# Softmax attention with the exponentials as the stationary operand and 65 value columns moving

### What is the reference?

```python
B, S, D = x.shape          # 16, 2048, 1024; 16 heads of 64
q = (x @ Wq.T + bq).reshape(B, S, H, hd).transpose(0, 2, 1, 3)
k = (x @ Wk.T + bk).reshape(B, S, H, hd).transpose(0, 2, 1, 3)
v = (x @ Wv.T + bv).reshape(B, S, H, hd).transpose(0, 2, 1, 3)
q = _apply_rope(q, cos, sin)   # pairs: (xr*c - xi*s, xr*s + xi*c)
k = _apply_rope(k, cos, sin)
scores = softmax(einsum('bhqd,bhkd->bhqk', q, k) / sqrt(D), axis=-1)
out = einsum('bhqk,bhkd->bhqd', scores, v)
return out.transpose(0, 2, 1, 3).reshape(B, S, D) @ Wo.T
```

### What was edited?

The value matmul swaps its operands: 128x128 blocks of exponentials (4 per head) are stationary and 65 columns (64 values and a one) move, so a step has 8 matmuls of 65 columns in place of two of 512, and the result has tokens on its partitions. DVE takes 8 reciprocals per partition and multiplies out of PSUM in one instruction; PE then turns the 128x512 result back in 4 transposes and DVE copies it. The rotary swap is a DVE shuffle of bf16 in SBUF. The projections of k and of the first q group rotate over 4 PSUM halves instead of 2. v is smaller, so w_k keeps its place: its store and reload are gone, as is the second load of the bias of v.

```diff
-    v_sb = put(80, "v_sb", [128, NT, NCH, 192], BF16)
+    v_sb = put(96, "v_sb", [128, NT - 1, H, 66], BF16)
+    att = [sb("att0", [128, 4, 128], BF16), put(184, "att1", [128, 4, 128], BF16)]
+    v_l = sb("v_l", [128, H, 66], BF16)
...
-                sy.wait_ge(sm["wks"], V("wks", n))
                 sy.wait_ge(sm["pv"], V("pv", (s, NG * NCH * NT - 1)))
-                for hf in range(2):
-                    sy.dma_start(w_k[:, hf * 4:hf * 4 + 4, :], wks[:, hf * 4:hf * 4 + 4, :]
-                                 ).then_inc(sm[f"wr{hf}"], N(f"wr{hf}", n, 16))
...
+    def pe_att(t, s, i, bk):
+
+        t.wait_ge(sm["atm"], V("atm", (s, i)))
+        for b in range(4):
+            ins = t.transpose(turned(bk)[:, b * 128:(b + 1) * 128], att[i % 2][:, b, :], ident[:])
+        ins.then_inc(sm["atr"], N("atr", (s, i)))
...
         def values(i):
 
             qg, hp, kc = place_of(i)
+            if kc == 0 and i > 0:
+                t.wait_ge(sm["atm"], V("atm", (s, i // 16 - 1)))
             for hh in range(2):
-                if kc == 0 and i > 0:
-                    t.wait_ge(sm["nev"], V("nev", (s, i // 16 - 1, hh)))
-                ins = t.matmul(half[4 + hh], v_sb[:, kc, hp, hh * 64:hh * 64 + 128], e_sb[:, i % 4, hh * 512:(hh + 1) * 512],
-                               start=(kc == 0), stop=(kc == NT - 1))
+                for b in range(4):
+                    ins = t.matmul(half[4 + hh][:, b * 65:b * 65 + 65],
+                                   e_sb[:, i % 4, hh * 512 + b * 128:hh * 512 + b * 128 + 128],
+                                   v_of(kc)[:, 2 * hp + hh, 0:65], start=(kc == 0 and b == 0), stop=(kc == NT - 1),
+                                   skip_group_check=True)
             ins.then_inc(sm["pv"], N("pv", (s, i)))
...
-            if kc == 12 and qg + 1 < NG:
-                t.wait_ge(sm["qev"], V("qev", (s, "q", qg + 1, r)))
-                t.matmul(half[6], psw[:], raw[:, r % 2, :], start=True, stop=True
-                         ).then_inc(sm["qpm"], N("qpm", (s, "q", qg + 1, r)))
+            if kc == 10 and i > 16:
+                if qg + 1 < NG:
+                    t.wait_ge(sm["qev"], V("qev", (s, "q", qg + 1, r)))
+                elif r > 0 and (s == 0 or r < 5):
+                    t.wait_ge(sm["trd"], V("trd", (n, 1, r - 1) if s == 0 else (1, r - 1)))
+                pe_att(t, s, qg * 8 + r - 1, 6)
...
-    def dve_rotate(v, key, psem, bk, dst):
+    def dve_rotate(v, key, esem, dst):
 
         s, kind, g_, c = key
-        v.wait_ge(sm[psem], V(psem, key))
-        v.tensor_tensor(rt2[:, c % 2, :], half[bk], sin_t[:, g_ * 512:(g_ + 1) * 512], ALU.mult
-                        ).then_inc(sm["rope"], N("rope", (key, "t2")))
+        v.wait_ge(sm[esem], V(esem, key))
+        v.stream_shuffle(rt2[:, c % 2, :], raw[:, c % 2, :], PARTNER).then_inc(sm["rope"], N("rope", (key, "sh")))
+        v.wait_ge(sm["rope"], last("rope"))
+        v.tensor_tensor(rt2[:, c % 2, :], rt2[:, c % 2, :], sin_t[:, g_ * 512:(g_ + 1) * 512], ALU.mult
+                        ).then_inc(sm["rope"], N("rope"))
...
         def evict(i):
             v.wait_ge(sm["pv"], V("pv", (s, i * 16 + 15)))
-            if i > 0:
-                v.wait_ge(sm["nrm"], V("nrm", (s, i - 1)))
-            for hh in range(2):
-                v.tensor_copy(pv_x[:, hh, :], half[4 + hh]).then_inc(sm["nev"], N("nev", (s, i, hh)))
...
+            v.reciprocal(rs8[:], pv4[:, :, :, 64]).then_inc(sm["atm"], N("atm"))
+            v.wait_ge(sm["atm"], last("atm"))
+            v.tensor_tensor(att[i % 2][:].rearrange("p b (h d) -> p h b d", h=2), pv4[:, :, :, 0:64],
+                            rs8[:][:, :, :, None].broadcast_to([128, 2, 4, 64]), ALU.mult
+                            ).then_inc(sm["atm"], N("atm", (s, i)))
+
+        def put_back(i):
+            v.wait_ge(sm["atr"], V("atr", (s, i)))
+            v.tensor_copy(slot_q(s, i // 8)[:, i % 8, :], turned(7 if i == NG * NCH - 1 else 6)
+                          ).then_inc(sm["nrm"], N("nrm", (s, i)))
```

More of the change, by code:

```diff
@@ L52 @@
     "kev",
-    "pmm",
     "pt1",
@@ L56 @@
     "ones",
-    "wks", "wr0", "wr1",
     "vmm",
@@ L61 @@
     "qev",
-    "qpm",
     "st",
@@ L65 @@
     "pv",
-    "nev",
+    "atm",
+    "atr",
     "nrm",
@@ L136, in emit @@
     xs = nc.dram_tensor("xs", [NSEQ, S, D], F32, kind="Internal")
-    wks = nc.dram_tensor("wks", [128, NCH, D], BF16, kind="Internal")
     dr = {}
@@ L164, in emit @@
     ident = sb("ident", [128, 128], BF16)
-    psw = sb("psw", [128, 128], BF16)
     one1 = sb("one1", [128, 1])
@@ L199, in emit @@
     a_xe = put(176, "a_xe", [128, 2, D])
-    pv_x = put(184, "pv_x", [128, 2, 512])
-    pv_s = put(188, "pv_s", [128, 512])
     bv_bc = put(188, "bv_bc", [128, D], BF16)
@@ L209, in emit @@
     bk_c = sb("bk_c", [128, NCH])
+    rs8 = sb("rs8", [128, 2, 4])
     x_buf = [a_xt[:, 0, :], a_xt[:, 1, :], a_xe[:, 0, :], a_xe[:, 1, :]]
@@ L219, in emit @@
     tcs = sb("t_cs", [128, 2, 512], BF16)
-    sels = sb("t_sels", [128, NG, 128], BF16)
+    sels = sb("t_sels", [128, NG, 2, 128], BF16)
     frow = sb("t_frow", [1, 128])
@@ L308, in emit, with v_of, turned @@
     wide = [es.enter_context(nc.psum_tensor(f"wide{i}", [128, 2, 512], F32)) for i in range(2)]
-    bank = [es.enter_context(nc.psum_tensor(f"bank{i}", [128, 512], F32)) for i in range(4, 8)]
-    half = [wide[0][:, 0, :], wide[0][:, 1, :], wide[1][:, 0, :], wide[1][:, 1, :]] + [b[:] for b in bank]
+    pvw = es.enter_context(nc.psum_tensor("pvw", [128, 2, 512], F32))
+    bank = [es.enter_context(nc.psum_tensor(f"bank{i}", [128, 512], F32)) for i in range(6, 8)]
+    half = [wide[0][:, 0, :], wide[0][:, 1, :], wide[1][:, 0, :], wide[1][:, 1, :],
+            pvw[:, 0, :], pvw[:, 1, :]] + [b[:] for b in bank]
+    pv4 = pvw[:, :, 0:260].rearrange("p h (b d) -> p h b d", b=4)
+    def v_of(kc):
+        return v_sb[:, kc, :, :] if kc < NT - 1 else v_l[:]
+    def turned(bk):
+        return half[bk].bitcast(BF16)[:, 0:512]
     def flip(i):
@@ L325, in emit @@
     PH = ("a", "f", "b", "f")
+    PARTNER = [i ^ 1 for i in range(32)]
     def flip_at(s, ci):
@@ L352, in pool_init @@
         g.memset(ident[:], 0.0).then_inc(sm["const"], N("const"))
-        g.memset(psw[:], 0.0).then_inc(sm["const"], N("const"))
         g.memset(mask2[:], 1.0).then_inc(sm["const"], N("const"))
@@ L358, in pool_init @@
                         fill=1.0, base=0, pattern=[[-1, 128]], channel_multiplier=1)
[L360 to L364, removed]
         g.affine_select(out=mask2[:, 0:1], in_=mask2[:, 0:1], compare_op=ALU.is_ge,
@@ L368, in pool_init @@
         for b in range(NG):
[L369 to L372, removed]
+            for part in range(2):
+                s4 = sels[:, b, part, :].rearrange("p (h i two) -> p h i two", h=2, two=2)
+                for odd in range(2):
+                    g.affine_select(out=s4[:, :, :, odd], in_=s4[:, :, :, odd], compare_op=ALU.not_equal,
+                                    fill=-1.0 if part == 1 and odd == 0 else 1.0, base=-32 * b,
+                                    pattern=[[0, 2], [-1, 32]], channel_multiplier=1)
+        g.memset(v_sb[:, :, :, 64:65], 1.0)
+        g.memset(v_l[:, :, 64:65], 1.0)
         g.memset(one1[:], 1.0)
@@ L417, in pool_attn_a @@
         for s in range(NSEQ):
-            if s > 0:
-                g.wait_ge(sm["nrm"], V("nrm", (s - 1, NG * NCH - 1)))
-            g.dma_start(bv_bc[:], dr["abv"][0:1, :].partition_broadcast(128)).then_inc(sm["bv"], N("bv", (n, s), 16))
+            if s == 0:
+                g.dma_start(bv_bc[:], dr["abv"][0:1, :].partition_broadcast(128)).then_inc(sm["bv"], N("bv", n, 16))
             if s == 0:
@@ L434, in pool_attn_a @@
                 pool_cos(g, "kev", (s, "q", 0, c), c, 0)
[L435 to L438, removed]
             if s == 1:
                 g.wait_ge(sm["rdv"], V("rdv", (1, 0, "idx")))
+                g.memset(v_l[:, :, 64:65], 1.0).then_inc(sm["ones"], N("ones", s))
                 g.wait_ge(sm["vmm"], V("vmm", (s, NG * 8 - 1)))
@@ L646, in sp_attn_a @@
             load_kv(sy, 0, t)
-            if t == 8:
-                for hf in range(2):
-                    sy.wait_ge(sm[f"wk{hf}"], V(f"wk{hf}", n))
-                sy.dma_start(wks[:], w_k[:]).then_inc(sm["wks"], N("wks", n, 16))
         for s in range(NSEQ):
@@ L823, in pe_chunk @@
         key = (s, kind, g_, c)
-        prev = before_chunk(key, 2)
+        prev = before_chunk(key, 4)
         if prev and prev[1:3] in (("k", 0), ("k", 1), ("k", 2), ("k", 3), ("q", 0)):
@@ L829, in pe_chunk @@
                 t.wait_ge(sm[f"{wname}{cc // 4}"], V(f"{wname}{cc // 4}", n))
-            ins = t.matmul(half[c % 2], w[:, cc, c * 128:(c + 1) * 128], slot_x(s, g_)[:, cc, :],
+            ins = t.matmul(half[c % 4], w[:, cc, c * 128:(c + 1) * 128], slot_x(s, g_)[:, cc, :],
                            start=(cc == 0), stop=(cc == NCH - 1))
         ins.then_inc(sm["kmm"], N("kmm", key))
```

(76 more changed lines are left out.)

### Where does the old version spend its time?

The page is one execution under the profiler, slowest core; times in us unless marked ns, Lnnn a source line. Parts: engine busy times, 40 slices in busy tenths (PEclk is TensorE's granted clock), DMA queues, the critical chain, the costliest instruction groups (busy, mean ns, idle before and its releaser), DMA issues.

```text
span 3288.3 us, 48272 instructions; the slowest of 8 cores (3246.2 to 3288.3 us)
## 1 busy us (share of the span) xinstructions
PE 3104.3 (94%) x16066; PEld 1280.3 (39%) x16066; DVE 1455.0 (44%) x2180; ACT 1752.0 (53%) x2001; POOL 725.5 (22%) x838
## 2 busy tenths in 40 slices
PE   4899999997899999989999999899999989999999
PEld 2332222222432222223444444445544544444444
DVE  4735555565745455553322222156665543132222
ACT  4349999993429999986322222245545442232322
POOL 4500000001510000021323311233232432224111
PEclk9999999999999999999999999999999999999999
DMA  9200001114110000144543612511221535424111
GB/s 190 51 1 1 14 33 33 39 62 135 33 26 1 14 26 27 45 97 116 122 103 77 128 63 73 116 52 65 78 72 52 115 73 148 84 71 103 52 52 52
DMA packets 78990, 221.33 MB, mean 67 GB/s; under 512 B 13152, under 2 KB 17312, under 8 KB 78368
## 3 DMA queue, kind: packets, MB, share of 16 engines
q1 hardware_dynamic: 53824, 163.13, 15.0%
q0 software_dynamic: 24928, 55.11, 11.0%
HBM read 204.06 MB, written 69.21 MB: 83 GB/s over the span
## 4 chain that ended last, share of the span: by engine, by line
PE 74%; DVE 8%; ACT 7%; issue 5%; DMA 2%; POOL 1%; another core or an unknown queue 1%; SPq 0%; DVEq 0%; ACTq 0%; POOLq 0%
PE wide L1042 13%; PE wide L1021 13%; PE bank L946 11%; PE wide L936 7%; PE bank L1070 6%; PE wide L1091 6%; ACT e_sb L1599 5%; PE bank L1194 3%; PE bank L956 3%; PE bank L878 3%; PE bank L856 3%; PE bank L776 2%; DVE pv_x L1327 1%; DMA a_xt<-xin 1%
## 5 line engine op out<-in xcount | busy, mean ns | idle before, releaser
L1599 ACT ACTIVATE e_sb<-wide 128x1024 bf16<-128x1024 f32 x1024 | 1020.9, 1026 | 91.5 <-PE bank L946 37.0
L946 PE MATMUL bank<-e_sb,v_sb 128*128 128x512 bf16 x2048 | 621.0, 381 | 13.2 <-DVE pv_x L1327 9.9
L1021 PE MATMUL wide<-f_xnT,w1s 128*128 128x512 bf16 x2048 | 448.9, 380 | 5.4 <-ACT h_sb L1605 5.4
L1042 PE MATMUL wide<-h_sb,w2s 128*128 128x512 bf16 x2048 | 452.6, 379 | 0.0
L1605 ACT ACTIVATE h_sb<-wide,b1f 128x512 bf16<-128x512 f32 x256 | 175.7, 687 | 477.2 <-PE wide L1021 475.6
L936 PE MATMUL wide<-ring,k_sb 64*128 64x512 bf16 x2048 | 401.2, 388 | 20.4 <-ACT e_sb L1599 19.7
L462 POOL TENSOR_TENSOR rt<-raw,cos_t 128x512 bf16<-128x512 bf16 x128 | 146.7, 1151 | 866.4 <-DVE raw L1365 819.9
L1021 PEld LDWEIGHTS wide<-f_xnT,w1s 128*128 128x128 bf16 x2048 | 200.5, 98 | 248.8 <-issue 9.6
L1042 PEld LDWEIGHTS wide<-h_sb,w2s 128*128 128x128 bf16 x2048 | 198.7, 98 | 229.8
L936 PEld LDWEIGHTS wide<-ring,k_sb 64*128 64x128 bf16 x2048 | 102.0, 93 | 446.4 <-issue 446.4
L1632 ACT ACTIVATE rs_sb<-wide,b2f 128x512 bf16<-128x512 f32 x128 | 87.9, 687 | 327.5 <-PE wide L1042 297.7
(11 more groups left out here) (249 smaller groups left out, 3616.3 us busy)
## 6 DMA issues: line engine op xcount, KB each, us to landing
f_xt<-xs SPq DMA_DIRECT2D x64, 512.0 KB, 4.2
a_xt<-xin SPq DMA_DIRECT2D x48, 512.0 KB, 4.6
xs<-f_xt SPq DMA_DIRECT2D x32, 512.0 KB, 2.7
b_xt<-xs SPq DMA_DIRECT2D x32, 512.0 KB, 3.8
xs<-b_xt SPq DMA_DIRECT2D x32, 512.0 KB, 2.8
yout<-f_xt SPq DMA_DIRECT2D x32, 512.0 KB, 2.7
xs<-a_xt SPq DMA_DIRECT2D x28, 512.0 KB, 2.7
a_xe<-xin SPq DMA_DIRECT2D x16, 512.0 KB, 8.9
```

Source lines behind the costliest of these rows:

```text
L946: ins = t.matmul(half[4 + hh], v_sb[:, kc, hp, hh * 64:hh * 64 + 128], e_sb[:, i % 4, hh * 512:(hh + 1) * 512], start=(kc == 0), stop=(kc ...
L1021: ins = t.matmul(half[fc % 2], f.w1[s][:, c, fc * 128:(fc + 1) * 128], f.xnT[G % 2][:, c, :], start=(c == 0), stop=(c == NCH - 1))
L1042: ins = t.matmul(half[2 + jc % 2], f.w2[s][fc // 8][:, fc % 8, jc * 128:(jc + 1) * 128], f.h[:, fc, :], start=(fc == 0), stop=(fc == NFC - 1))
L1599: a.activation(e_sb[:, i % 4, :], wide[i % 2][:].rearrange("p a b -> p (a b)"), AF.Exp, scale=INV_SCALE_A).then_inc(sm["ex"], N("ex", (s, i)))
```

### How fast was the old version?

| what | us |
|---|---|
| time, median of 3 runs (lowest, highest) | 3308.74 (3296.11, 3626.22) |
| profiled execution: span of the slowest core (cores: 3246.2 to 3288.3) | 3288.3 |
| PE, ACT, DVE, POOL busy in it | 3104.3, 1752.0, 1455.0, 725.5 |
| first exponential's start to the last one's end, first sequence | 210.9 to 763.4 |
| the same, second sequence | 963.6 to 1523.6 |
| value matmuls, 2048 (busy) | 621.0 |
| score matmuls, 2048 (busy) | 401.2 |
| exponentials, 1024 (busy) | 1020.9 |
| reciprocals of 128x512, 64 (busy) | 214.6 |
| granted TensorE clock, mean of core 7 | 0.989 |

### What was predicted before the run?

PE was taken to bound the attention steps, with ACT next. Saving 150 us in attention and about 10 between the sequences, nothing in the k projection, gave 3308 - 160 = about 3145 us, between 3085 and 3220.

### Faster or slower?

Run time went down by 3.5%.

The changed kernel took 3190.97 us (median of four runs; 3170.84 to 3215.52), the kernel before 3308.74 (median of three runs; 3296.11 to 3320.79). A fourth run of the kernel before, 3626.22 us, fell in a slower state and is left out here and in the ratio. The ratio is 0.965, 95% interval 0.9567 to 0.9734: 3.5% faster. The page shown is of core 7, the slowest, which ended at 3214.0 us while core 0 ended at 3117.7; cores 4 to 7 had a lower granted clock there than cores 0 to 3 (0.979 against 0.988).

The account below looks back on a forecast made before the run.

Parts of the forecast that it names:

- The price of a short matmul: Attention step on PE: 0.03 us from start to start, so eight of 65 columns take about 0.25 us against 0.43.
- the forecast's way to a slower kernel: Value matmuls: each weight load open at 98 ns, step 1.43 us, kernel about 3660 us; slower by over 2%: 0.04.
- ACT as the next limit: Attention steps: PE falls from 1.08 to about 0.90 us, then ACT's 0.92 us per step sets the pace.
- The mean step: Attention: 0.94 us per step in place of 1.086 over 1024 steps, 150 us saved.
- the wait between pairs of heads: Attention, between head pairs: PE waits about 1 us for reciprocal and multiply, mostly hidden by two steps of scores ahead.
- 10 us were forecast: Between the sequences: of PE's waits of 3.89 us for normalizing and 8.18 for a residual, about 10 us should go.
- Nothing either way: k projection: dropped swap matmuls gain little, as the chain runs through DVE and POOL, and DVE gets a shuffle more.

### Why was the prediction right, and where 46 us of it went?

The forecast was 3145 us, 160 less than before, between 3085 and 3220; measured were 3190.97, 3.5% less (ratio 0.965, interval 0.9567 to 0.9734). The main cause of the gain is the one named: in an attention step the value matmuls took PE 0.43 us as two of 512 columns and a quarter of a microsecond as eight of 65, and PE, whose 1.08 us had been the step, fell below ACT, whose 0.92 us became the step. This is shown by the run in which the eight matmuls moved 128 columns instead of 65 and the new normalizing on DVE stayed: the step went back to 1.10 us and the attention stretches (first exponential's start to the last one's end, one for each sequence) to 561 to 563 us, against 482 to 483 with 65 columns and 551 before. So the short moving operand brought the gain, and the cheaper normalizing by itself did not.

- **The price of a short matmul was read rightly.** It was forecast at 0.03 us from start to start, from a run of eight with 64 columns in the linear attention; the trace after has 0.031 for 65 columns, and the run with 128 columns 0.057. The weight loads, 98 ns each in the trace, did not stand open, which was the forecast's way to a slower kernel. The Trainium skill ("TensorE: Matmul & The Clock Gate", Back-to-back issue gap) gives about 81 ns per matmul of 128 columns for a sustained stream of loads and matmuls; the run with 128 columns does not agree, 57 ns in runs of eight, and the measurement decides.
- **ACT as the next limit was right, but PE is close behind.** The mean step was forecast at 0.94 us and measured at (483.2 + 481.6) / 1024 = 0.942 on core 0. The forecast took most of the wait between pairs of heads to be hidden, and so it was: reciprocal and multiply take DVE 0.21 + 0.69 us, and the step at that place is 1.21 us (median of the middle two query groups), 0.3 over the others. With half of each exponential left out the stretches fell only 46.5 us further, and a full step then took PE 0.89 us, close to the 0.90 forecast for it. Halving the exponential is worth no more than that here.
- **Attention gave 137 us, not 150.** The term of the sum that was mis-sized is the starting point: 1.086 us per step was taken from core 7, whose second stretch (560.0 us) was longer than its first (552.5). Core 0 had 551.1 twice, 1.076 per step, and 1024 x (1.076 - 0.942) = 137. Core 7 itself gave 129: its stretches after were 484.8 and 498.6 us.
- **Between attention and the next k projection 10 us were forecast and 12.8 came** (34.6 to 21.8 us on core 0). With w_k stored to HBM again and its 2 MB read back in that place, 7.1 of them were gone, and 6 to 9 by the means over several cores; the rest is not isolated.
- **"Nothing either way" for the k phase was wrong: it cost 20 us**, 6.4 before the first attention and 13.6 before the second. The prediction weighed swap matmuls dropped from PE against a shuffle more on DVE, and said itself that the chain there runs through DVE and POOL; then the shuffle could not be free. It takes 0.68 us, and the multiply by the sines, which had read PSUM in 0.68 us, stays as a second instruction of 0.43 to 0.86, while the add fell from 1.17 to 0.43. A rotation on DVE went from 1.95 to 2.17 us, PE ran ahead and then stood 8.79 and 8.60 us before v. With the swap put back on PE in these phases alone, and the four PSUM halves of the projection back to two, 23.0 us came back (12.0 before the first attention, 11.0 between the two) and the wait was 0.60 us. More came back than was lost, since the start was then 5.6 us shorter than before; another part of the change saves time there, and it is not isolated.
- **The sum**: the forecast's own terms give 3308 - 160 = 3148 us, which it rounds to 3145. On core 0 137.4 + 12.8 - 20.0 + 5.5 in the other layers = 135.7 us, its span's 3253.4 - 3117.7, 24 short of 160. The time counts the slowest core, which gained less, 3308.74 - 3190.97 = 118 us by the medians, another 18 short. In the profiled execution core 7 took 96 us longer than core 0, 77 of it after attention, where its other layers went from 1764.7 us to 1814.0. PE waited 46.3 us there for three tiles (f_xt and qts from DVE, rs_sb from ACT), where it had waited 12.9 for them before and core 0 shows none, and the stores of f_xt to HBM took 5.0 us to land in the median, 2.7 before. Why core 7 fell behind is open: no experiment was made on it. The 75 us of room above the forecast took all this in; none of it touches the mechanism.

PE also paid for standing still: from 840 to 860 us, around the end of the wait of 8.60 us, the granted clock of core 0 was 0.74 in the mean: eight matmuls of v took 3.57 us, at the lower level of 1.2 GHz, that take 1.89 at 2.4 GHz (as in the run with the swap back on PE). Row of the windows after, core 0 (window; length, then busy us and instructions of PE, PEld, DVE, ACT and POOL; granted clock, DMA share, GB/s):

```profile
840.00:860.00 20.00, 13.43 (x49) 5.58 (x51) 9.57 (x19) 0.69 (x1) 2.07 (x3) 0.74 0.00 1
```

### What carries over to other kernels?

When one matmul operand is short (64 values and a one), let that one move and make the long one stationary: PE's time goes with the moving columns as long as the weight loads stay hidden, and a run of short matmuls already in the trace tells the price beforehand. Before counting the whole of it, read the pace of the engine next in line from a place where it runs unhindered, as from the first four exponentials here; that pace, not PE's alone, bounds the gain. And when work is moved to an engine to relieve another, ask in each stage which engine ends last there: the same shuffle that fits in the attention steps cost some 20 us in the k phase, where DVE was the chain.

### What was not expected of the hardware?

- One DVE multiply of 128x512 in bf16, both inputs in SBUF, took 0.43 us alone and 0.86 while POOL's multiply of 1.15 us ran, in the k phase of the trace after; the multiply that read PSUM took 0.68 in the kernel before. On core 0 after, all 19 of these multiplies that overlapped no POOL instruction took 0.42 to 0.43 us, and the 109 that overlapped one 0.72 in the median. The Trainium skill ("SBUF — State Buffer", SBUF: two separate sides) says that DVE instructions with two SBUF inputs and GpSimd instructions that read SBUF take one pair of ports in turns, whole instruction by whole instruction. The trace agrees in kind; no run here isolates it.
- A matmul of 128 moving columns cost 0.057 us from start to start and one of 65 cost 0.031, with the same 128x128 weight load of 98 ns before each, so the load does not show even at 31 ns.
